# Expert stage: gate weight applied ahead of the down product, result summed transposed in PSUM

### What is the reference?

```python
w, idx = _gate(xf, gate_w)            # 6 experts of 4 groups, weights sum to 2.5
c = jnp.zeros((T, E), xf.dtype).at[jnp.arange(T)[:, None], idx].add(w)
g = jnp.einsum('td,eid->tei', xf, w11)
u = jnp.einsum('td,eid->tei', xf, w33)
act = jax.nn.silu(g) * u
y = jnp.einsum('tei,te,edi->td', act, c, w22)
shared = jax.nn.silu(xf @ sw1.T) * (xf @ sw3.T) @ sw2.T
return (y + shared).reshape(x.shape)
...
x = x + jnp.tanh(g_ffn[1]) * _L1_ffn_ref(_layernorm(x, axis=-1), ...)
```

### What was edited?

The gate weights are transposed on VectorE (32x32 blocks), stored to a DRAM tensor `c_rows` of one row per expert, and each row is loaded back to all 128 partitions. VectorE multiplies silu(g) by that row before the multiply with u. The down product is made transposed (D on the partitions, 512 tokens in the columns) and all 34 experts are summed into the same four PSUM banks; Y and its additions are gone. At the end the sum is copied to SBUF, transposed by TensorE and added to X; the first 512 tokens during the last two steps. Gate and up signal separately. Split weights go round four buffers instead of two. The group choice of the last attention unit covers four tiles and stands later; expert choice is done in two pieces of four tiles. The output leaves in four stores.

```diff
+            def store_rows(a):
+                sp.wait_ge(c_turned, a + 1)
+                for q in range(4):
+                    rows = c_rows[:, a * 512:(a + 1) * 512].rearrange("e (t q j) -> q e t j", t=4, q=4)
+                    sp.dma_start(rows[q], cT[32 * q:32 * q + 32, 4 * a:4 * a + 4, :]).then_inc(s_row[a], 16)
+                sp.wait_ge(s_row[a], 64)
+
+            def load_row(i, w):
+                e, a = w % 2, w // 2
+                sp.dma_start(cb[:, e, a * 512:(a + 1) * 512],
+                             c_rows[bass.ds(2 * i + e - NSH, 1), a * 512:(a + 1) * 512].rearrange("e n -> (e n)").partition_broadcast(P)).then_inc(s_cb[w], 16)
...
+            with sp.Fori(2, N - 1) as i:
+                for w in range(4):
+                    sp.wait_ge(c_mul, 4 * i - 7 + w)
+                    load_row(i, w)
+                    if w < 2:
+                        load_expert(w, 2 * i + 2 + w, 2 * i + w + 1)
...
+            for b in range(B):
+                sp.wait_ge(final_done, 2 * b + 2)
+                sp.dma_start(out[b].rearrange("(t p) d -> p t d", p=P), X[:, 2 * b:2 * b + 2, :]).then_inc(s_out, 16)
...
-            def down1(parts, e, n, s, first):
+            def down1(r, n, w, start=False, stop=False):
+                s, a = w % 2, w // 2
                 pe.wait_ge(act_done, n + 1)
-                for i in range(4):
-                    if i % 2 == 0 and not first:
-                        pe.wait_ge(y_added, 4 * (n - 2) + i + 2)
-                    last = mm3(ps[:, 4 + 2 * s + i // 2, (i % 2) * D:(i % 2 + 1) * D], cut(aT_p, every, s, slice(i * P, i * P + P)),
-                               cut(parts, every, e, slice(2 * KD * INTER, EW)), True, True)
-                    if i % 2:
-                        last.then_inc(y_done, 1)
+                for m in range(KD):
+                    at = (2 * KD + m) * INTER
+                    hi, lo = cut(ring[r], every, 0, slice(at, at + P))
+                    x_hi, x_lo = cut(aT_p, every, s)
+                    o = ps[:, 4 + 2 * a + m, :]
+                    mm(o, hi, x_hi, start=start, stop=False, skip_group_check=True)
+                    mm(o, hi, x_lo, start=False, stop=False, skip_group_check=True)
+                    last = mm(o, lo, x_hi, start=False, stop=stop, skip_group_check=True)
...
+                last.then_inc(y_done, 1)
...
                 chain(nc.vector.tensor_tensor(w, w, csum[:, at].unsqueeze(2).to_broadcast([P, k, E]), ALU.mult))
+                nc.vector.transpose(cT[:, at, :].rearrange("p t e -> p (t e)"), w.rearrange("p t e -> p (t e)")).then_inc(c_turned, 1)
...
-                    if ending and j == 7:
-                        read_gates(0, 6, 1, 3, 0)
-                        choose_groups(0, 6)
                     if old and j >= 1:
                         add_output(j - 1)
...
                         chain(stats(6))
                         variances(6, 7)
-                        choose_experts(0, 6)
+                        read_gates(0, 6, 1, 3, 0)
+                        choose_groups(0, 4)
                         v.wait_ge(rstd_ready, 5)
                         normalise(6, 7)
...
                     if j == UB - 1 and ending:
+                        choose_experts(0, 4)
                         multiply(0, 0)
...
             def half(i, w):
-                n, a = 4 * i + w, w % 2
-                e, z = 2 * i + (w - 1) // 2, 1 - a
-                multiply(n, a)
-                v.wait_ge(y_added, 4 * (n - 1))
-                add1(e, n - 1, z, z, 0)
-                act_rest(n, a)
-                add1(e, n - 1, z, z, 2)
+                n, s, e, a = 4 * i + w, w % 2, w % 2, w // 2
+                v.wait_ge(silu_done, n + 1)
+                v.wait_ge(s_cb[w], 16 * i)
+                nc.vector.tensor_tensor(hT[:, s, :], hT[:, s, :], cb[:, e, a * 512:(a + 1) * 512], ALU.mult).then_inc(c_mul, 1)
+                v.wait_ge(c_mul, n - 3)
+                multiply(n, s)
+                act_rest(n, s)
+
+            def finish(a):
+                for t in range(4 * a, 4 * a + 4):
+                    v.wait_ge(y_turned, t // 2 * 2 + 2)
+                    src = ps[:, (4, 0)[a] + t % 4 // 2, (t % 2) * D:(t % 2 + 1) * D]
+                    nc.vector.scalar_tensor_tensor(out=X[:, t, :], in0=src, scalar=tg[:, 3:4], in1=X[:, t, :],
+                                                   op0=ALU.mult, op1=ALU.add).then_inc(final_done, 1)
...
             multiply(1, 1)
             last_rest(7)
-            add1(0, 0, 0, 0, 0, True)
             act_rest(1, 1)
-            add1(0, 0, 0, 0, 2, True)
+            multiply(2, 0)
             read_gates(6, 8, 2, 7, L)
-            multiply(2, 0)
...
             act_rest(2, 0)
...
-            choose_groups(6, 8)
-            choose_experts(6, 8)
+            choose_groups(4, 8)
             multiply(3, 1)
...
             act_rest(3, 1)
...
+            choose_experts(4, 8)
+            with v.Fori(1, N - 1) as i:
                 for w in range(4):
                     half(i, w)
```

More of the change, by code:

```diff
@@ L78, in build @@
         rstd = sb("rstd", [P, T])
-        W_p = pair("W", [P, 2, EW])
-        c = sb("c", [P, T, NSH + E])
+        W1_p = pair("W1", [P, 1, EW])
+        c = sb("c", [P, T, E])
+        cT = sb("cT", [P, T, E])
         gmax = sb("gmax", [P, T, NGRP + 4])
@@ L145, in build @@
                 KT = pair("KT", [P, NG, 4 * P], part)
+                v_at = nc.sbuf_base
                 V = pair("V", [P, 4, KVW], part)
@@ L153, in build @@
                 qsc = sb("qsc", [P, 4, REP], F32, part)
+                qt_at = nc.sbuf_base
                 QT = pair("QT", [P, 2, GW], part)
@@ L166, in build @@
                 aT_p = pair("aT", [P, 2, 512], part)
-                Y = sb("Y", [P, T, D], F32, part)
+                yT = sb("yT", [P, 2, KD, 512], F32, part)
             lnT_p = [over(f"lnT_{part}", [P, KD, T * P], kvw_at + 8192 * i, F32R) for i, part in enumerate(("hi", "lo"))]
@@ L171, in build @@
             W = kst[:, :, :].rearrange("p c n -> p (c n)")[:, 0:2 * EW].rearrange("p (e n) -> p e n", e=2)
-            W0_p = [over(f"W0_{part}", [P, 1, EW], bat_at + 3072 * i, F32R) for i, part in enumerate(("hi", "lo"))]
+            ring = [[over(f"W0_{part}", [P, 1, EW], bat_at + 3072 * i, F32R) for i, part in enumerate(("hi", "lo"))], W1_p]
+            for r in range(2):
+                ring.append([over(f"W{2 + r}_{part}", [P, 1, EW], v_at + 8192 + 3072 * (2 * r + i), F32R) for i, part in enumerate(("hi", "lo"))])
+            cb = over("cb", [P, 2, T * P], qt_at)
             gx = [over("gx0", [E, 512], bat_at + 6144), over("gx1", [E, 512], kst_at + 6144)]
@@ L189, in build @@
         s_exp = [sem(f"expert_loaded{i}") for i in range(2)]
+        s_row = [sem(f"gate_rows_stored{a}") for a in range(2)]
+        s_cb = [sem(f"gate_rows_loaded{w}") for w in range(4)]
         s_out = sem("out_stored")
@@ L277, in build @@
         w_split = sem("w_split")
-        gu_done = sem("gu_done")
+        g_done = sem("g_done")
+        u_done = sem("u_done")
+        c_mul = sem("c_mul")
+        c_turned = sem("c_turned")
+        y_first = sem("y_first")
+        yT_first = sem("yT_first")
+        yT_second = sem("yT_second")
+        y_turned = sem("y_turned")
         silu_done = sem("silu_done")
@@ L283, in build @@
         y_done = sem("y_done")
-        y_added = sem("y_added")
         final_done = sem("final_done")
+        c_rows = nc.dram_tensor("c_rows", (E, T * P), F32, kind="Internal").ap()
         block = es.enter_context(nc.Block())
         UB = 2 * NG
+        N = (E + NSH) // 2
         def keys(j):
@@ L337, in _ @@
                              ctxT_in[bass.ds(b, 1)].rearrange("b p n -> p (b n)")).then_inc(s_ctb, 16)
-            sp.wait_ge(v_done, 4 * B)
[L339 to L344, removed]
@@ L345, in _, with load_expert @@
-            sp.wait_ge(final_done, 1)
-            sp.dma_start(out.rearrange("b (t p) d -> p (b t) d", p=P), X[:, :, :]).then_inc(s_out, 16)
-            sp.wait_ge(s_out, 16)
+            def load_expert(e, x, split):
+                if split is not None:
+                    sp.wait_ge(w_split, split)
+                sp.dma_start(W[:, e, :], experts[x] if split is None else experts[bass.ds(x, 1)].rearrange("a p n -> p (a n)")).then_inc(s_exp[e], 16)
+            def store_rows(a):
[4 more added lines that the diff above has]
+                sp.wait_ge(s_row[a], 64)
@@ new lines, in load_row @@
+            def load_row(i, w):
+                e, a = w % 2, w // 2
+                sp.dma_start(cb[:, e, a * 512:(a + 1) * 512],
+                             c_rows[bass.ds(2 * i + e - NSH, 1), a * 512:(a + 1) * 512].rearrange("e n -> (e n)").partition_broadcast(P)).then_inc(s_cb[w], 16)
+            sp.wait_ge(v_done, 4 * B)
+            load_expert(0, 0, None)
+            load_expert(1, 1, None)
+            load_expert(0, 2, 1)
+            load_expert(1, 3, 2)
+            sp.wait_ge(s1_done, 2 * UB * B)
```

(168 more changed lines are left out.)

1 line of the change is left out of this document (removed).

### What does the profiler show before the change?

How to read it: one execution, slowest core, us unless ns; L and a number is a source line. 1 busy time by engine, 2 the same in 40 slices (tenths; PEclk the granted TensorE clock), 3 DMA queues, 4 the chain that set the end, 5 groups by cost and what they waited for, 6 DMA issues and landing times.

```text
span 899.9 us, 13237 instructions
## 1 busy us (share of the span) xinstructions
PE 761.4 (85%) x4153; PEld 609.9 (68%) x4156; DVE 656.9 (73%) x1297; ACT 391.9 (44%) x783; POOL 427.7 (48%) x420
## 2 busy tenths in 40 slices
PE   2606537599989999899989888889999999999995
PEld 2503323477766877677767777667888888888884
DVE  3896943667786768866696776587877877877876
ACT  1203323366755666656755655532222223323321
POOL 3064103455793667845594556421443443443440
PEclk9856868799999999999999999989999999999998
DMA  7313000000000000000000000000111111111101
GB/s 261 141 47 93 1 12 12 1 1 1 1 1 12 0 0 0 0 12 0 0 0 11 25 0 1 18 24 31 45 43 52 44 43 52 43 44 52 40 30 47
DMA packets 15468, 27.98 MB, mean 31 GB/s; under 512 B 1552, under 2 KB 8272, under 8 KB 15184
## 3 DMA queue, kind: packets, MB, share of 16 engines
q1 hardware_dynamic: 13904, 27.07, 9.1%
q10 hardware_dynamic: 1536, 0.56, 0.2%
HBM read 26.58 MB, written 1.05 MB: 31 GB/s over the span
## 4 chain that ended last, share of the span: by engine, by line
PE 65%; DVE 22%; issue 4%; ACT 4%; DMA 2%; SPq 1%; POOL 1%; DVEq 0%; ACTq 0%
PE ps L697 17%; PE ps L699 17%; PE ps L698 17%; PE ps L895 3%; PE ps L907 3%; PE ps L965 3%; DVE nmx L1295 3%; DVE paT_lo L1207 2%; PE ps L941 2%; DMA w2f<-in_w2T 1%; DVE qf L1372 1%; ACT qraw L638 1%; ACT qsq L642 1%; DVE XN L1089 1%; DVE big L1153 1%
## 5 line engine op out<-in xcount | busy, mean ns | idle before, releaser
L477 POOL TENSOR_TENSOR W_hi<-kst,numbers 128x768 fp32r<-128x768 f32 x34 | 50.1, 1474 | 157.3 <-PE ps L699 157.3
L454 POOL TENSOR_TENSOR pa<-pa,rin 128x384 f32<-128x384 f32 (+1 forms) x64 | 62.5, 977 | 130.2 <-DVE rin L1313 130.1
L1468 DVE SCALAR_TENSOR_TENSOR Y<-ps,c,Y 128x256 f32<-128x256 f32 x264 | 114.6, 476 | 0.6 <-PE ps L699 0.6
L697 PE MATMUL ps<-lnT_hi,W_hi 128*128 128x512 f32 x272 | 108.3, 398 | 0.0
L699 PE MATMUL ps<-lnT_hi,W_lo 128*128 128x512 f32 x272 | 107.6, 396 | 0.0
L698 PE MATMUL ps<-lnT_lo,W_hi 128*128 128x512 f32 x272 | 107.6, 395 | 0.0
L660 ACT ACTIVATE hT<-ps 128x512 f32<-128x512 f32 x68 | 40.7, 598 | 143.6 <-PE ps L699 143.6
L561 ACT ACTIVATE pa<-ps,nbq,qsc 128x384 f32<-128x384 f32 (+1 forms) x128 | 91.9, 729 | 8.9 <-DVE nbq L1302 8.9
L555 ACT ACTIVATE paT_hi<-ps 128x512 fp32r<-128x512 f32 x112 | 62.6, 596 | 68.0 <-PE ps L965 67.9
L1239 DVE TENSOR_TENSOR aT<-hT,ps 128x512 f32<-128x512 f32 x68 | 46.9, 689 | 61.4 <-ACT hT L660 61.4
L1207 DVE TENSOR_TENSOR paT_lo<-ps,paT_hi 128x512 fp32r<-128x512 f32 x112 | 73.4, 681 | 19.1 <-ACT paT_hi L555 19.1
(11 more groups left out here) (230 smaller groups left out, 1992.1 us busy)
## 6 DMA issues: line engine op xcount, KB each, us to landing
kst<-in_experts SPq DMA_DIRECT2D x34, 384.0 KB, 2.9
stag<-in_wq SPq DMA_DIRECT2D x2, 1024.0 KB, 8.5
stag<-in_wo SPq DMA_DIRECT2D x2, 1024.0 KB, 5.5
X<-in_x SPq DMA_DIRECT2D x4, 256.0 KB, 4.7
ctxT<-in_ctxT_in SPq DMA_DIRECT2D x1, 1024.0 KB, 12.2
ctx_sb<-in_ctx_in SPq DMA_DIRECT2D x1, 1024.0 KB, 15.1
ctB<-in_ctxT_in SPq DMA_DIRECT2D x4, 256.0 KB, 2.6
out_dram<-X SPq DMA_DIRECT2D x1, 1024.0 KB, 4.5
```

The costliest lines, as they stand in the source:

```text
L454: nc.gpsimd.tensor_tensor(pa[:, s, i, 0:n], pa[:, s, i, 0:n], rin[:, s, i:i + 1].to_broadcast([P, n]), ALU.mult).then_inc(pn_done, 1)
L477: link(nc.gpsimd.tensor_tensor(parts[0][:, to, :], W[:, e, :], numbers[:, 0:1].to_broadcast([P, EW]), ALU.mult), w_hi, x + 1)
L697: mm(out, lhs[0], rhs[0], start=start, stop=False)
L1468: nc.vector.scalar_tensor_tensor(out=Y[:, t, :], in0=src, scalar=c[:, t, bass.ds(e, 1)], in1=Y[:, t, :], op0=ALU.mult, op1=ALU.add).then_i ...
```

### How fast was the old version?

| | before |
|---|---|
| median of 3 runs | 898.96 us (898.67 to 902.02) |
| the profiled execution's own time, and its span | 901.7 us, span 899.9 us |
| TensorE busy | 761.4 us, 85% of the span |
| VectorE, ScalarE, GpSimd busy | 656.9, 391.9, 427.7 us |
| experts, 640 to 880 us: TensorE busy, granted clock | 240 of 240 us, 1.00 |
| 580 to 590 us: TensorE busy, granted clock | 6.15 of 10 us, 0.96 |
| 590 to 600 us: TensorE busy, granted clock | 9.64 of 10 us, 0.70 |
| 600 to 640 us: TensorE busy, granted clock | 37.0 of 40 us, 1.00 |
| multiply of two 128x512 operands on VectorE (line 1239) | 689 ns each |
| load of an expert's weights, 384 KB, issue to landing | 2.9 us |
| load of the context of one batch, 256 KB, issue to landing | 2.6 us |
| store of the result, 1024 KB, issue to landing | 4.5 us |

### What was predicted before the run?

The prediction took TensorE to bound the expert stage and summed 898.96 - 3.5 - 1 - 4 + 1.5 = 892 us, between 888 and 898, with 0.70 for faster by over 0.5%, 0.22 for within it and 0.08 for slower.

### Faster or slower?

New time over old: 1.0184, so slower.

| | before | after |
|---|---|---|
| median | 900.11 us (4 runs, 898.67 to 902.02) | 916.25 us (4 runs, 914.84 to 919.41) |
| ratio to before | 1 | 1.0184, 95% interval 1.0154 to 1.0213 |
| span of the profiled execution | 899.9 us | 917.6 us |

The account below looks back on a forecast made before the run.

Parts of the forecast that it names:

- VectorE drops four adds a step and takes one 128x512 product: Expert steps: VectorE's changed work hides behind TensorE; its chain of about 4.2 us fits 5.6 us from gate half to down product.
- The 68 steps gain nothing.: Expert loop: six down matmuls of 512 columns cost 1.40 us against 1.41 for twelve of 256, so no gain.
- The last attention unit: -3.5 us, and -1 us for the clock.: End of attention: moving the group choice behind the addition into X removes TensorE's 3.49 us wait; clock recovery adds -1 us.
- The choice for four tiles ahead of the first gated step: +1.5 us.: Start of experts: choosing experts for four tiles in one piece (3.3 us) holds TensorE up once, +1.5 us.
- The tail: -4 us.: Kernel end: one half finishes early; the last half costs copy, transposes, updates and a smaller store landing sooner, -4 us.
- The strongest way to the other side: First gated steps: second half's gate rows come late, TensorE stands some 12 us, clock sinks, 904 us; slower had 0.08.

### Why was the prediction wrong?

The forecast was 892 us with 0.70 for faster; measured were 916.25 us. The main cause is a collision of VectorE and GpSimd: a VectorE operation with both inputs in SBUF stands still until the GpSimd instruction under way has ended. The changed kernel has two of these in each step's chain (the gate product, which is silu times the row of gate weights, and the low part of the activation) where the old one had one, and runs the two weight splits of a pair of experts one step apart where the old one ran them two apart. With the second split alone moved one step later, the kernel took 894.99 us; with GpSimd's splits cut to 16 of 768 columns, 890.99 us; with the gate product cut to 16 of 512 columns, 896.83 us.

The Trainium skill, page "SBUF — State Buffer", section "SBUF: two separate sides", calls the port pair of these two engines an exclusive lock for the whole instruction, where the loser fully blocks, and names a VectorE operation with two SBUF inputs against a GpSimd operation that reads SBUF. The traces agree: a product of 16 columns that takes 0.18 us by itself took 1.78 us.

- **VectorE drops four adds a step and takes one 128x512 product, both in the shadow of TensorE; the chain of about 4.2 us fits the 5.6 us.** This step failed. It weighed the product by its busy time at rest, from a multiply (689 ns) that reads one operand from PSUM. VectorE indeed works less (637.4 us against 656.9), but the adds that went had read one operand from PSUM and were not held by GpSimd, and the product that came reads SBUF twice. With GpSimd idle the chain takes 3.6 us; beside two splits in a row it took 6.8 us, and TensorE waited 1.3 us once in four steps. The sign stood on the page of before: the low part of the activation, from two SBUF inputs, took 1013 ns on average, and the operation of the same size with one input in PSUM 681 ns. The other sign was in a part of the diff that is not shown: the splits used to wait for down products two steps apart, and now wait for those of two adjacent steps (`pool.wait_ge(y_done, 4 * i - 5 + e)`).
- **"The 68 steps gain nothing."** Right in kind for TensorE. In a stretch without waits four steps take 16.74 us in the kernel with the second split later (184.1 us for 44 steps), against 16.91 before (186.0 us): six matmuls of 512 columns cost about 0.04 us less than twelve of 256, 2.8 us over 68 steps that the sum did not have. The changed kernel takes 18.29 us for four steps, so a wait costs 1.55 us.
- **The last attention unit: -3.5 us, and -1 us for the clock.** The wait of 3.49 us is gone. After it TensorE had run at a granted clock of 0.50, the lower level (1.2 GHz), from 590.3 to 596.1 us, with matmuls of 512 columns started every 0.43 us rather than 0.23; by estimate that is worth 2.6 us of the 5.8 and not 1. The first gate matmul comes 5.5 us earlier. But the low clock came back behind the new waits of the next item.
- **The choice for four tiles ahead of the first gated step: +1.5 us.** This step failed too: the first eight steps lose 9.9 us. TensorE stands 3.1 us for the last normalised tile. The first expert choice (3.6 us) stands ahead of that tile's work on VectorE, so that the normalisation starts only 2.6 us earlier than before (599.90 against 602.48), while TensorE is ready for it 4.8 us earlier (598.42 against 603.26); with the choice moved away, in the kernel with the later split, the wait fell from 3.11 to 0.84 us. And TensorE stands 4.3 us at the first gated step (the first whose activation is multiplied by its gate weight), behind a choice that took 6.3 us and not 3.3; two of its small operations stood behind GpSimd, 0.17 us each by themselves:

```profile
617.08 2.17 POOL L531 TENSOR_TENSOR W_lo<-kst,W_hi 128x768 fp32r<-128x768 f32 x1
617.47 1.82 DVE L1358 TENSOR_SCALAR kt<-gpick 128x32 f32<-128x32 f32 x1
```

```profile
621.26 1.83 POOL L531 TENSOR_TENSOR W_lo<-kst,W_hi 128x768 fp32r<-128x768 f32 x1
...
621.72 0.18 DVE L1370 RECIPROCAL csum<-csum 128x4 f32<-128x4 f32 x1
621.94 1.18 DVE L1371 TENSOR_SCALAR csum<-csum 128x4 f32<-128x4 f32 x1
```

  With a third wait of 0.6 us, and less the 2.0 us for which the old kernel stood there, this is 6.0 us of waiting. About 4 us more are the clock: behind each of the two long waits TensorE ran at the lower level, for 5.6 and 3.4 us, with the same 0.43 us from one matmul to the next, an estimate of 2.5 and 1.5 us. The first stretch, busy time by engine, then the granted clock, DMA share and GB/s:

```profile
601.50:607.10 5.60, 5.59 (x17) 4.37 (x18) 3.00 (x3) 3.20 (x5) 5.34 (x3) 0.50 0.52 159
```

  The profiled execution of the kernel with the later split had the same wait of 3.11 us and kept 1.00 behind it, so the wait alone does not settle the clock.
- **The tail: -4 us.** Measured 4.4 us: +22.1 at the first gate matmul of the last step, +17.7 at the end. The agreement is in part luck: the terms that stand there (3.26 + 4.5 against 0.65 + 0.5 + 1.6 + 2.6) give 2.4 us. The last additions into Y, 1.66 us at 890.08 in the old kernel, which X waited for, and a wait of 1.46 us for the last low part stood in no term.
- **The strongest way to the other side** named the gate rows coming late. They did not: in the loop their transfers could be cut to a quarter and the kernel took 917.19 us. The slower outcome came by a way that the forecast did not list.

The terms add up: -5.5 at the first gate matmul, +9.9 in the first eight steps, +1.4 from step 8 to 12, +16.6 from 12 to 60, -0.3 to the last step, -4.4 in the tail, which is +17.7 us between the two spans. The two ends and the head cancel (-5.5 + 9.9 - 4.4), so the whole loss is that of the loop from step 8 on. The kernel with the later split, whose loop has no waits, took 5.8 us less than the old one (894.99 against 900.81).

### What carries over to other kernels?

Busy time of an engine off the critical path is not the price of an operation added to a chain: ask where its inputs lie, and what GpSimd does at that time. When an operation of VectorE moves from PSUM inputs to two SBUF inputs, look at each GpSimd instruction that can be under way there, and leave the chain time to recover between them: here two splits two steps apart cost TensorE nothing, and one step apart 1.55 us a pair. A changed order of work changes when buffers come free, and so the spacing of work on other engines, though no line of theirs adds work; here one constant in a wait was worth 2.3% (916.25 to 894.99 us).

### What did the runs show of the hardware?

A held operation costs waiting, and its size hardly matters: 16 columns took 1.78 us behind a 2.18 us GpSimd instruction, 512 columns 2.20 us behind one of 2.17 us. GpSimd is held too: its instruction of 1.83 us took 2.17 us when it started behind a low part at work. Some operations with one SBUF input were held: 0.17 us became 1.82 us for a 128x32 scalar operation and 1.18 us for a 128x4 one. A reciprocal (0.18 us) and a reduction (0.29 us) beside the same GpSimd instruction were not, nor was the multiply with one input in PSUM (0.69 us beside the split). Held time counts as busy time: for the same instructions from 640 to 880 us VectorE was busy 186 us with the full splits spaced out, and 119 us with the narrow ones. Row transfers that took the traffic from 57 to about 100 GB/s made no difference to any of these.
